# Graph attention in four layers: the tail's last projection and last three norms in halves, its features scaled by ScalarE

### What is the reference?

```python
# x: (16, 1024, 128), adj: (1024, 1024) of 0 and 1, one in 32 set
def masked_layer(h, adj, W, a):            # layers 0, 2, 3
    Wh = h @ W
    e = leaky_relu((Wh @ a_src)[:, :, None] + (Wh @ a_dst)[:, None, :], 0.2)
    return softmax(where(adj > 0, e, very_negative), -1) @ Wh

def eight_heads(h, adj, ...):              # layer 1
    for each head: e = softmax(leaky_relu(s1 + s2, 0.2), -1)
                   out += avg_w[head] * sigmoid(where(adj > 0, e, NEG_BIG) @ (h @ W[head]))

h = relu(layernorm(x)); x = x + layer0(h)
h = relu(layernorm(x)); x = x + layer1(h)
h = relu(layernorm(x)); x = x + elu(layer2(h))
h = relu(layernorm(x)); x = x + layer3(h)
```

### What was edited?

The last projection is made in two halves, with a product between them. The last three norms are made in halves: the first half of the targets gets its statistics, moments and centred values ahead of the second (for the last norm with a tile between the halves), and `turn` and `values` are in halves too, with half a tile's products, late products or whole products between them. VectorE's tiles move: for `l2_a`, the denominators of the last head and the work of the last but one come after tile 1 instead of tile 2, tiles 6 and 7 come after the norm; each map's last tile is made after `exponents`, ahead of `late_factor`. The features of the last three maps are scaled by ScalarE, one tile of 128x128 at a time, instead of by VectorE in one operation. TensorE waits for each such tile by itself.

```diff
+LATE_VALUES = (LAST_HEAD + 2, LAST_HEAD + 3, LAST_HEAD + 4)
+HALVED_NORMS = ((2, 1), (3, 0), (3, 1))
...
+            def half_norm(layer, b, half):
+                l, ts = norm_index(layer, b), slice(TH * half, TH * half + TH)
+                row_stats(layer, b, half)
+                dve.wait_ge(stats_done, 2 * l + half + 1)
+                for it in range(T)[ts]:
+                    last = nc.vector.bn_aggr(mom[:, l, it, :], stats[:, it, :])
+                if half == 0:
+                    last.then_inc(half_moments, 1)
+                    dve.wait_ge(half_moments, HALVED_NORMS.index((layer, b)) + 1)
+                else:
+                    last.then_inc(moments_done, 1)
+                    dve.wait_ge(moments_done, l + 1)
+                    nc.vector.tensor_scalar(var_eps[:, l], mom[:, l, :, 1], EPS, None, ALU.add).then_inc(var_ready, 1)
...
+                nc.vector.tensor_tensor(h[:, b, ts], x[:, b, ts], mom[:, l, ts, 0:1].to_broadcast([P, TH, D]),
+                                        ALU.subtract).then_inc(centred, 1)
+
+            def late_factor(m):
+                l = norm_index(masked_layer(m), batch_of(m))
+                wait_for(dve, late_value, T * LATE_VALUES.index(m))
+                dve.wait_ge(u_ready, masked_index(m) + 1)
+                nc.vector.tensor_tensor(factor[:], v[:, m % 2, :, D], rstd[:, l], ALU.mult).then_inc(factor_ready, 1)
...                                                       # VectorE's program
-            for k in range(T):
+            for k in range(6):
                 tile(l2_a, k)
                 if k == 0:
                     weigh(LAST_HEAD - 2)
-                if k == 2:
+                if k == 1:
                     head_scale(LAST_HEAD)
                     head_work(LAST_HEAD - 1)
...
             for half in range(2):
                 weigh_last(half)
-                row_stats(2, 1, half)
-            row_moments(2, 1)
-            centre(2, 1)
+                half_norm(2, 1, half)
+            tile(l2_a, 6)
             prepare(l2_b)
             exponents(masked_index(l2_b))
-            scale_values(l2_b)
+            tile(l2_a, 7)
+            late_factor(l2_b)
...
             for half in range(2):
                 elu(0, half)
-                row_stats(3, 0, half)
-            row_moments(3, 0)
-            centre(3, 0)
-            for k in (6, 7):
-                tile(l2_b, k)
+                half_norm(3, 0, half)
+            tile(l2_b, 6)
             prepare(l3_a)
             exponents(masked_index(l3_a))
-            scale_values(l3_a)
+            tile(l2_b, 7)
+            late_factor(l3_a)
...
             tile(l3_a, 3)
-            for half in range(2):
-                elu(1, half)
-                row_stats(3, 1, half)
-            row_moments(3, 1)
-            centre(3, 1)
+            elu(1, 0)
+            half_norm(3, 1, 0)
             tile(l3_a, 4)
+            elu(1, 1)
+            half_norm(3, 1, 1)
+            tile(l3_a, 5)
+            tile(l3_a, 6)
             prepare(l3_b)
             exponents(masked_index(l3_b))
-            tile(l3_a, 5)
-            scale_values(l3_b)
-            tile(l3_a, 6)
             tile(l3_a, 7)
+            late_factor(l3_b)
...                                                       # ScalarE's program
+            def late_values(m, lo, hi):
+                act.wait_ge(factor_ready, masked_index(m) + 1)
+                act.wait_ge(v_copied, masked_index(m) + 1)
+                act.wait_ge(tile_used, T * (m - 1))
+                for jt in range(lo, hi):
+                    nc.scalar.activation(v[:, m % 2, jt, 0:D], v_raw[:, jt], ACT.Copy,
+                                         scale=factor[:, jt:jt + 1]).then_inc(late_value, 1)
...
             copy_row(l2_b)
+            late_values(l2_b, 0, 2)
             copy_mean(l2_b)
+            late_values(l2_b, 2, T)
...
             copy_row(l3_a)
+            late_values(l3_a, 0, 2)
             copy_mean(l3_a)
+            late_values(l3_a, 2, 4)
             scale_elu(l2_b, range(EARLY_TARGETS[l2_b]), step + 1)
             elu_exp_half(l2_b, 0)
             scale_elu(l2_b, range(EARLY_TARGETS[l2_b], T), step + 2)
             elu_exp_half(l2_b, 1)
+            late_values(l3_a, 4, T)
...
             copy_row(l3_b)
+            late_values(l3_b, 0, 2)
             copy_mean(l3_b)
+            late_values(l3_b, 2, T)
...                                                       # TensorE's program
+                if m in LATE_VALUES:
+                    pe.wait_ge(late_value, T * LATE_VALUES.index(m) + k + 1)
...
             products(l2_a, 0)
+            project(LAST_HEAD, 0, TH)
             products(l2_a, 1)
-            project(LAST_HEAD)
+            project(LAST_HEAD, TH, T)
             products(l2_a, 2)
-            products(l2_a, 3)
-            products(l2_a, 4)
...
-            turn(2, 1)
-            values(l2_b)
+            turn_half(2, 1, 0)
+            products(l2_a, 3, range(TH))
+            values_half(l2_b, 0)
+            turn_half(2, 1, 1)
+            products(l2_a, 3, range(TH, T))
+            values_half(l2_b, 1)
             spread_max(l2_b)
-            products(l2_a, 5)
+            products(l2_a, 4)
             source_row(l2_b)
             mean(l2_b)
+            products(l2_a, 5)
             products(l2_a, 6)
...                                                       # between the products of l2_b
-                if k == TURN_AT:
+                if k == 3:
                     pe.wait_ge(row_ready, 2 * row_step(l2_b))
-                    turn(3, 0)
-                    values(l3_a)
+                    turn_half(3, 0, 0)
+                if k == 4:
+                    values_half(l3_a, 0)
+                    turn_half(3, 0, 1)
+                    late_products(l2_b, 4, 5)
+                    values_half(l3_a, 1)
                     spread_max(l3_a)
+                if k == 5:
+                    late_products(l2_b, 5, 6)
...                                                       # between the products of l3_a
                 if k == 3:
                     pe.wait_ge(row_ready, 2 * row_step(l3_a))
-                    turn(3, 1)
-                    values(l3_b)
+                    turn_half(3, 1, 0)
+                if k == 4:
+                    values_half(l3_b, 0)
+                    turn_half(3, 1, 1)
+                if k == 5:
+                    values_half(l3_b, 1)
                     spread_max(l3_b)
-                if k == 4:
+                if k == 6:
                     source_row(l3_b)
                     mean(l3_b)
```

More of the change, by code:

```diff
@@ L283, in gat_stack @@
         half_tile = sem("half_tile")
+        half_moments, late_value = sem("half_moments"), sem("late_value")
         stats_done, moments_done, var_ready = sem("stats_done"), sem("moments"), sem("var_ready")
@@ L532, in moments @@
                 row_moments(layer, b)
+            def half_norm(layer, b, half):
[11 more added lines that the diff above has]
+                    nc.vector.tensor_scalar(var_eps[:, l], mom[:, l, :, 1], EPS, None, ALU.add).then_inc(var_ready, 1)
+                if layer == 2:
+                    dve.wait_ge(head_v_ready, H * (b + 1))
+                nc.vector.tensor_tensor(h[:, b, ts], x[:, b, ts], mom[:, l, ts, 0:1].to_broadcast([P, TH, D]),
[5 more added lines that the diff above has]
+                nc.vector.tensor_tensor(factor[:], v[:, m % 2, :, D], rstd[:, l], ALU.mult).then_inc(factor_ready, 1)
             def centre(layer, b):
@@ L958, in copy_values @@
                 wait_for(act, mean_done, n)
-                wait_for(act, v_ready, n)
+                wait_for(act, v_ready, min(n, B + 1))
                 first, _, third = VALUE_BANKS[m]
@@ L1230, in turn, with turn_half, values_half @@
                 l = norm_index(layer, b)
[L1231 to L1237, removed]
+                for half in range(2):
+                    turn_half(layer, b, half)
+            def turn_half(layer, b, half):
+                l = norm_index(layer, b)
+                dst = turns(layer, b)[:, half]
+                pe.wait_ge(centred, 2 * l + half + 1)
+                for it in range(TH):
+                    last = nc.tensor.transpose(dst[:, it * P:(it + 1) * P], h[:, b, TH * half + it, :], ident[:])
+                last.then_inc(turned, 1)
             def values(m):
+                for half in range(2):
+                    values_half(m, half)
+            def values_half(m, half):
                 layer, b = masked_layer(m), batch_of(m)
@@ L1250, in values @@
                 w = w_wide[:, W_ROW[layer], :]
-                for jt in range(T):
-                    if jt % TH == 0:
-                        pe.wait_ge(ht_ready, 2 * l + jt // TH + 1)
+                pe.wait_ge(ht_ready, 2 * l + half + 1)
+                for jt in range(TH * half, TH * half + TH):
                     last = nc.tensor.matmul(val(m, jt), h_t[:, b, jt * P:(jt + 1) * P], w, start=True, stop=True)
```

(24 more changed lines are left out.)

### What did one profiled run look like?

The page is one execution under the profiler, slowest core; times in us unless marked ns, Lnnn a source line. Parts: engine busy times, 40 slices in busy tenths (PEclk is TensorE's granted clock), DMA queues, the critical chain, the costliest instruction groups (busy, mean ns, idle before and its releaser), DMA issues.

```text
span 440.1 us, 7032 instructions; the slowest of 8 cores (435.1 to 440.1 us)
## 1 busy us (share of the span) xinstructions
PE 423.2 (96%) x2684; PEld 274.2 (62%) x2684; DVE 372.2 (85%) x640; ACT 261.5 (59%) x412; POOL 74.3 (17%) x78
## 2 busy tenths in 40 slices
PE   7789989999999999999999999999999899999896
PEld 7679984445545455454554545555545478989796
DVE  4769789899989999686897998878988885989894
ACT  2657158599887886585866868668487022433300
POOL 2066242200000500000000200000600001715350
PEclk9889899999999999999999999999999999999999
DMA  4960002030320221302212033031110200000011
GB/s 135 264 212 3 0 5 95 2 96 3 95 97 1 95 51 47 100 6 90 54 45 96 4 96 96 2 95 45 52 50 4 81 13 1 2 1 1 1 49 48
DMA packets 9265, 24.58 MB, mean 56 GB/s; under 512 B 2320, under 2 KB 3088, under 8 KB 9232
## 3 DMA queue, kind: packets, MB, share of 16 engines
q1 hardware_dynamic: 8800, 24.00, 17.3%
q10 hardware_dynamic: 432, 0.14, 0.2%
HBM read 22.95 MB, written 1.18 MB: 55 GB/s over the span
## 4 chain that ended last, share of the span: by engine, by line
PE 83%; DVE 10%; DMA 2%; issue 2%; ACT 1%; DVEq 0%; SPq 0%; ACTq 0%
PE ps L1353 49%; PE ps L1361 14%; PE ps L1474 7%; DVE tiles L636 4%; PE ps L1458 3%; PE ps L1437 3%; PE ps L1254 2%; DMA tiles<-adj_t_in 1%; PE ps L1286 1%; DVE stats L516 1%; DMA x_all<-x_in 1%; PE ps L1235 1%; DVE x_all L678 1%; DVE work L676 1%; DVE h L542 1%
## 5 line engine op out<-in xcount | busy, mean ns | idle before, releaser
L1353 PE MATMUL ps<-tiles,v 128*128 128x512 f32 x512 | 229.4, 596 | 0.0
L636 DVE SCALAR_TENSOR_TENSOR tiles<-r_row,batch_cols,mask_gt 128x1024 f32<-128x1024 f32 x127 | 159.6, 1285 | 26.0 <-PE ps L1353 26.0
L1353 PEld LDWEIGHTS ps<-tiles,v 128*128 128x128 f32 x512 | 93.8, 190 | 105.3 <-issue 102.9
L1100 ACT ACTIVATE sign<-r_row,batch_cols 128x1024 bf16<-128x1024 f32 x128 | 136.1, 1137 | 30.9 <-PE ps L1458 28.8
L1361 PE MATMUL ps<-v,tiles 128*128 128x129 f32 x768 | 94.8, 283 | 1.9 <-DVE tiles L636 1.8
L1361 PEld LDWEIGHTS ps<-v,tiles 128*128 128x128 f32 x768 | 91.5, 198 | 4.4 <-DVE tiles L636 2.7
L406 POOL TENSOR_TENSOR rstd<-var_eps,minus_half 128x8 f32<-128x8 f32 x8 | 17.5, 2182 | 187.4 <-DVE var_eps L527 187.4
L1474 PEld LDWEIGHTS ps<-w_heads,work_t 128*128 128x128 f32 x256 | 30.8, 192 | 9.5 <-issue 9.5
L1108 ACT ACTIVATE z<-ps 128x1024 f32<-128x1024 f32 x15 | 15.4, 1024 | 35.8 <-issue 24.2
L1088 ACT ACTIVATE v<-h,batch_cols 128x128 f32<-128x128 f32 x120 | 36.5, 390 | 0.0
L636 DVE SCALAR_TENSOR_TENSOR tiles<-r_row,q,mask_gt 128x1024 f32<-128x1024 f32 x28 | 35.8, 1308 | 0.1
(11 more groups left out here) (150 smaller groups left out, 338.7 us busy)
## 6 DMA issues: line engine op xcount, KB each, us to landing
scale_row<-scales_d SPq DMA_DIRECT2D x16, 512.0 KB, 4.0
r_row<-row_exps_d SPq DMA_DIRECT2D x15, 512.0 KB, 4.9
tiles<-adj_t_in SPq DMA_DIRECT2D x8, 512.0 KB, 12.6
scales_d<-scale_t SPq DMA_DIRECT2D x64, 1.0 KB
out<-x_all SPq DMA_DIRECT2D x4, 256.0 KB, 2.2
x_all<-x_in SPq DMA_DIRECT2D x2, 256.0 KB, 3.7
x_all<-x_in SPq DMA_DIRECT2D x1, 512.0 KB, 9.5
off<-w_out_in SPq DMA_DIRECT2D x1, 512.0 KB, 15.7
```

Source lines behind the costliest of these rows:

```text
L636: nc.vector.scalar_tensor_tensor(tiles[:, k, :], r_row[:, m % ROWS, :], q_j, mask[:, k, :], ALU.max, ALU.mult).then_inc(tile_ready, 1)
L1100: nc.scalar.activation(sign[:, k, :], r_row[:, m % ROWS, :], ACT.Sign, bias=batch_cols[:, b, MINUS_Q, k, hd:hd + 1]).then_inc(sign_ready, 1)
L1353: last = nc.tensor.matmul(acc_t(m, half), v[:, m % 2, k, 0:D], tiles[:, k, half * HALF:(half + 1) * HALF], start=(k == 0), stop=(k == T - 1))
```

### How long did it take before?

| | before |
|---|---|
| time, median of 3 runs | 440.97 us (440.89 to 442.96) |
| profiled execution, its own time | 441.92 us |
| span of its slowest core (core 0) | 440.1 us |
| spans of the other cores | 435.1 to 439.4 us |
| TensorE busy (matmul) | 423.2 us, 96% |
| VectorE busy | 372.2 us, 85% |
| ScalarE busy | 261.5 us, 59% |
| mean granted TensorE clock of core 0 | 0.988 |

### What happened to the run time?

New time over old: 0.9969, so close to no change.

| | before | after |
|---|---|---|
| time, median | 441.1 us (19 runs) | 439.97 us (19 runs) |
| ratio | | 0.9969, interval 0.9958 to 0.9980 |
| profiled span of the slowest core | 440.1 us (core 0) | 437.6 us (core 1) |
| VectorE busy on that core | 372.2 us | 368.6 us |
| ScalarE busy on that core | 261.5 us | 269.0 us |

A forecast was written before the change was run, and what follows sets the result against it. TensorE was taken to set the tail's pace, so at most its 5.5 us of waits could go; 4.1 us off less 1.2 us of new waits gave 440.97 - 2.9 = 438.1 us, range 435.9 to 440.9 us.

The forecast's parts named there:

- The 1.3 us should go.: Tail: TensorE's 1.3 us wait on the last head but one goes, its work moved ahead of a 1.27 us VectorE tile.
- The 2.0 us should mostly go: Tail: TensorE's 2.0 us wait on centred values mostly goes, with 0.97 us less work ahead of the first transposes.
- the copy waits of 0.8 us: Tail: TensorE's waits of 0.8 us on the copied transposes get matmuls to cover them.
- The maximum's 1.4 us stay: Tail: TensorE's 1.4 us wait on the column maximum stays, still spread directly after the last value matmuls.
- New waits of 1.2 us.: Last norm: VectorE's tile between halves, little TensorE cover and late tiles 4 and 5 add an estimated 1.2 us.
- The other side: Last two norms: TensorE stands a whole tile at second transposes and tile 5; 5.1 us in, 4.1 off, 442.0 us.

### Why was the forecast right in its sign and wrong in its size?

**The main cause.** Nearly all of the gain is one edit, and the rest of the change cancels itself. The tail is timed here on TensorE, from the last head's sign sums to its last group of 52 products. The move of the last heads' denominators and work ahead of one tile of VectorE gave by itself 1.21 of the 1.26 us that the tail lost, and the change without it gave 0.06 us (ratio 0.9994, 0.9979 to 1.0009). Most of the cancelling takes place between the last two norms. VectorE's chain to the last norm starts at the reciprocals of the map `l2_b`, and these wait for TensorE's early sums of that map (six of its eight target tiles). The change uses 8 late matmuls of `l2_b` (source tiles 4 and 5, the last two target tiles) as filler, work that keeps TensorE busy while other engines finish, before those sums; before the change they stood behind them. That takes 0.9 us (8 at 114 ns) from the work with which TensorE covers the chain, and makes the chain start 0.86 us later: 54.23 us after the last sign sums, where the kernel with the move alone has 53.37 us. Put into the kernel with the move and without any halves, that filler alone lengthened the wait on the last norm from 1.70 to 2.42 us and the tail from 86.18 to 86.83 us, by 0.65 us, on cores whose clock stayed up. The whole change with only the last norm put back whole has 87.04 us on such cores, so the other parts (the halved projection, the two earlier norms in halves, ScalarE's scaling, VectorE's order) cost another 0.21 us together. The halved last norm then wins back what was lost: 87.04 became 86.13 us, 0.91 us less. With 4 of the 8 products put back behind the sums the tail fell by 0.44 us, their own length.

**"The 1.3 us should go."** Right. The wait of 1.26 us on the projection is gone, and one of 0.21 us has come at the first half of the last projection.

**"The 2.0 us should mostly go, and the copy waits of 0.8 us get matmuls to cover them."** By name right, in sum wrong. The waits on centred values fell to 0.44 us and those on the copy to 0.33 us. But in the last norm 1.93 us of waits (1.70 and 0.23) became 1.82 us: 0.18 ahead of the first transposes, 0.57 on tile 4, 0.44 on the second half, 0.63 on tile 5. VectorE works there for 14.8 us without a gap, and splitting its work didn't make it end sooner: the last centring ends 66.67 us after the sign sums (408.06 + 0.68 - 342.07), with a tile ahead of it, and ended after 65.56 us before (407.63 + 1.29 - 343.36).

**"The maximum's 1.4 us stay"** (TensorE's waits before it spreads the column maximum). Right: three waits of 0.45 us after as before.

**"New waits of 1.2 us."** This is the step that failed: what the change brings in was put at 1.2 us, an estimate, and measured about 2.7 us. After the change 0.21 + 0.33 + 1.82 = 2.36 us of waits stand in place of the 1.26 + 0.30 + 0.50 + 1.93 = 3.99 us that were to go. Another 3.99 - 2.36 - 1.26 = 0.37 us of the gain is missing without a wait in the trace's list. It lies in TensorE's own groups, whose work the forecast took as unchanged: counted from start to start without the waits, the 48 value matmuls of the three norms took 6.08 us in three groups before and 6.54 us in six after, the 460 products 0.17 us more, the 24 transposes 0.34 us less and the other groups about 0.1 us more. In part it is a wait too short for the list: in the norm before the last, centring of the second half ends at 385.57 + 0.68 = 386.25 us, and its transposes start at 386.31, where the value matmuls ahead of them ended at 386.17. Why the short groups otherwise take longer wasn't tested. So 2.7 us came back, not 1.2. Of the 1.5 us between, 0.44 us is shown for half of the filler, so about 0.9 us for all of it, an estimate, and 0.37 us is the groups' own time; the rest, some 0.2 us, stays open. The estimate looked only at what VectorE puts between the halves, and took the start of its chain as given. It didn't ask where that start comes from (TensorE's own sums), nor what covers the chain (the products behind these sums), though the diff moves just those products.

**That VectorE's chain sets these waits** was shown from its side too: with the row of `l3_a` made earlier and its tile 1 made in VectorE's idle time ahead of the reciprocals, the tail fell by another 1.07 us and the kernel took 0.9931 (0.9908 to 0.9954) of the time before. The two edits weren't tried apart.

**The other side** (a whole tile's wait, 1.27 us, twice in each of two norms, 442.0 us) didn't come: the longest new wait is 0.63 us, and the second norm has no wait on tiles.

Open is what ScalarE's scaling is worth by itself. It takes 1.23 us from VectorE in each map, and as far as the traces show it holds nobody up, but no run took it out alone. Ahead of the last norm the time could hardly help: after the change VectorE waited 2.26 us there for the row of `l3_a`, which it hadn't to before, and then 0.91 us for TensorE's sums. With all halves it nets to nothing.

### What carries over to other kernels?

Before you move work about as filler, find what releases the chain that the filler is to cover. Filler ahead of that release delays the chain, the same matmuls behind it cover it: 8 of them on the wrong side cost 0.65 us in one kernel here, and 4 put back on the right side gave 0.44 us in another. And when a change has many parts, put one marker at each end of the stretch in the trace and run the parts alone; on cores whose clock stayed up the marks agreed to 0.04 us or better, where the times spread by over 1 us.

### What did the runs show of the hardware?

TensorE's granted clock fell after waits less than 1 us longer than that of the kernel before. After its wait of 1.70 us it stayed at 1.00 of full speed (2.4 GHz) on all 8 cores, and their tails agree to 0.02 us. After waits of 2.57 us (the change with the last norm whole) five of eight cores went to 0.50 (1.2 GHz), after 2.42 us (the move and the filler ahead of the sums, without halves) six of eight; the others stayed up after the same wait. On the core where it was down for longest, 16 value matmuls took 3.80 us instead of 2.02 us, on the other ten 2.55 to 3.37 us, and the tail grew by 1.0 to 2.3 us. Before the wait TensorE had worked through 84 products in 9.6 us, and had been at work for 14 us or more since its last wait.

The Trainium skill, "TensorE: Matmul & The Clock Gate", section "What's actually happening", has two levels, 1.2 GHz when idle and 2.4 GHz when busy. The stretches of 0.50 and of 1.00 in the trace agree; those of 0.85 and 0.87 lie between stretches of 1.00 and 0.50 and are read as means over a change.

The last norm in halves has waits of 1.82 us in all, none over 0.63 us, and the tails of that kernel agree to 0.02 us on all 8 cores. The same kernel with the norm whole has one wait of 2.57 us and loses the clock on five. Whether three short waits of 2.5 us in all would keep it wasn't tried.
